# First routed feed-forward of a two-layer perceiver: from scattering token rows into expert slots to gathering them by a list of tokens

## The chip, the cores and the metric

One core of one Trainium2 chip. The time is device microseconds (us) of one execution. The kernel before takes 1811.53 us, the median of 3 runs (1811.32 to 1815.54). The profile comes from one execution of its own, of 1807.29 us.

## The reference

The input x is 64 batches x 32 tokens x 256 features (2048 tokens), the context is 64 x 257 x 256. Six residual steps follow one another: a cross attention (causal), a self attention with rotary positions, a routed feed-forward, and then a second cross attention, self attention and routed feed-forward. The change lies in the third step and in the start of the fourth:

```python
# third step; x has been layer-normed, 2048 rows of 256
logits = x_flat @ router_w.T + router_b          # 32 experts
routed_idx = jnp.argmax(logits, axis=-1)         # one expert per token
h = jax.nn.relu(x_flat @ w1 + b1)                # 256 -> 64, per expert
y = jax.nn.relu(h @ w2 + b2)                     # 64 -> 256, per expert
out = y_all[routed_idx, jnp.arange(n)]           # added to x
# fourth step: cross attention of x to the context, 16 heads of 64
```

## The kernel before

The token matrix `X` stays in SBUF as 16 tiles of 128 rows. Each step of the reference is a block of five instruction streams (PE, DVE, ACT, POOL, SP) that is closed by a barrier of all engines. Semaphores order the streams inside a block, and each engine works through its stream in the order in which the code lists it.

`routed_ffn0` is made of two blocks. The first one (tags `L0fr`, lines 865 to 1045) layer-norms X into `XN`, which has a 257th column with the token's row number, and routes it in 4 passes of 4 tiles: PE turns the tiles and makes the logits, DVE finds the largest of 32 (`route`), PE multiplies the one-hots of the chosen experts with a triangle of ones and with ones (`ranks`), and DVE adds the results up (`counted`): the rank of each token among those of its expert. Then DVE turns the number of tokens of each expert into its first tile of 128 slots (`TB`, by doubling steps), adds rank and first slot (`POS`, lines 994 to 999), and lists the expert of each of the 48 slot tiles (`GE`, `EF`, `E32`, lines 1001 to 1005). SP has filled the DRAM tensor `x_slots` with zeros meanwhile (line 870) and loaded the weights of all experts `W0` (line 873). POOL waits for the zeros and for `POS` and scatters the 16 tiles of `XN` into their slots, one indirect DMA for each tile (line 1044).

The second block (tags `L0fe`, lines 1048 to 1203) goes over the 48 slot tiles two at a time, 24 units. SP loads a unit into one of 6 buffers `XS` (line 1079), PE turns it (`turn`, line 1095), DVE copies it out of PSUM (line 1148), and PE makes the hidden layer (`hidden`, line 1110) with weights that DVE has copied from `W0` by the tile's expert (`first_weights`, line 1141). ACT applies the first relu (line 1183), PE makes the output (`out`, line 1119), ACT applies the second relu into one of 4 buffers `Y` (line 1191). PE orders its work as turn(u), hidden(u-1), out(u-2). DVE works out from the 257th column where each slot's row belongs, empty slots going to rows of their own (lines 1151, 1157), and POOL scatters each tile to `y_rows` in DRAM, in the order of tokens (line 1202). After the loop ACT and DVE split the key weights of the next step into two parts (`wk_parts`, lines 1193 and 1169), SP waits for the last scatter and loads `y_rows` in 4 parts (line 1085), and DVE adds them to X (line 1174).

The third block is `cross_attention` (tags `L1x`, lines 1240 to 1706): 8 passes of 256 rows of X (2 tiles), and in each pass 8 batches of context. In a pass PE makes the queries (line 1366), turns them to the context's space (line 1380), and makes for each batch the scores (line 1342 into `pS`), the turned probabilities (line 1406) and the mixed context (line 1342 into `pM`), one batch ahead. DVE has for each batch four row maxima (1557), four scalings (1575), two splits (1564) and one addition (1545), and in the third batch of a pass the layer norm of the next pass. POOL has per batch a subtraction from the context (`shift_ctx`, 1690), then the low part of the next turned context (`ctx_t_rest`, 1683), then the low part of this context (1674). At the block's start the layer norm of pass 0 comes first on DVE (line 144).

## Time and profile before

| | us |
|---|---|
| median of 3 runs | 1811.53 |
| lowest, highest | 1811.32, 1815.54 |
| the profiled execution | 1807.29 |
| its span in the profile | 1805.2 |
| PE busy in the span | 1547.3 (86%) |
| DVE, ACT, POOL busy | 940.4 (52%), 753.5 (42%), 601.3 (33%) |
| mean granted TensorE clock, of full | 0.932 |

All positions below are microseconds from the start of the span. Of the 1805.2 us, the routing block lies at 243.7 to 304, the loop over slot tiles at 306 to 390, the cross attention at 391 to about 1128. A line of the timeline gives a start, the busy time, the engine, the line of the kernel, the operation with output and inputs, the shapes and the count, and in brackets the idle time before it with what ended it. "issue" there is time in which the engine waited for nothing that the profile shows.

### The profile page before, as it was taken

The page shows a single profiled execution, that of the slowest core. Times are in us where ns is not written, and L with a number is a line of the kernel's source. Part 1 is how long each engine was busy: PE and PEld are TensorE (multiplying, and loading weights), DVE is VectorE, ACT ScalarE, POOL GpSimd, SP SyncE. Part 2 cuts the span into 40 slices and gives each one's busy share as a digit, 9 for nine tenths or more (in the row PEclk, how much of TensorE's full clock was granted, in tenths as well). Part 3 has the DMA queues.
Part 4 walks back from the last instruction along what each step waited for, and adds up shares of the span by engine and source line. Part 5 has one row for each costly group of instructions (what it writes and reads, how often), then busy time and mean ns, then how long its engine had stood idle before and what let it go on. Part 6 is the DMA issues. An engine that isn't in the chain of part 4 may idle for free. (4 is left out here: it accounts for less than half of the span.)

```text
span 1805.2 us, 35953 instructions
## 1 busy us (share of the span) xinstructions
PE 1547.3 (86%) x12206; PEld 1139.4 (63%) x12207; DVE 940.4 (52%) x2564; ACT 753.5 (42%) x1668; POOL 601.3 (33%) x589
## 2 busy tenths in 40 slices
PE   5999761948999999999999997795469999999997
PEld 3655551837888878787878785464335665566554
DVE  2578753537575757676757573576412222222222
ACT  4664430436666666666666663552111111111111
POOL 3467513744333334342424241453601111111111
PEclk9999965969999999999999998896579999999999
DMA  7000056632222122121212121933941111111110
GB/s 228 27 3 2 2 146 226 196 117 73 60 59 59 58 58 63 53 67 50 73 44 73 44 74 32 386 116 124 400 173 24 21 23 21 23 21 23 20 23 12
DMA packets 118824, 148.91 MB, mean 82 GB/s; under 512 B 18754, under 2 KB 106946, under 8 KB 116674
## 3 DMA queue, kind: packets, MB, share of 16 engines
q1 hardware_dynamic: 108498, 129.74, 23.2%
q0 software_dynamic: 10224, 17.78, 4.3%
q8 instruction: 67, 1.10, 0.2%
q14 instruction: 35, 0.29, 0.1%
HBM read 99.88 MB, written 47.61 MB: 82 GB/s over the span
## 5 line engine op out<-in xcount | busy, mean ns | idle before, releaser
L1342 PE MATMUL L1x_pS<-L1x_ctx_t_parts,L1x_queries_to_context 128*128 128x258 f32 x1536 | 212.0, 288 | 13.2 <-DVE L1x_probs L1575 12.2
L1342 PEld LDWEIGHTS L1x_pS<-L1x_ctx_t_parts,L1x_queries_to_context 128*128 128x128 f32 x1536 | 197.2, 191 | 19.4 <-DVE L1x_probs L1575 8.5
L1342 PE MATMUL L1x_pM<-L1x_qt_parts,L1x_ctx_parts 128*128 128x512 f32 x768 | 196.5, 404 | 14.2 <-DVE L1x_qt_parts L1564 12.6
L1683 POOL TENSOR_TENSOR L1x_ctx_t_parts<-L1x_ctx_t,L1x_ctx_t_parts 128x514 fp32r<-128x514 f32 x64 | 76.6, 1197 | 388.4 <-ACT L1x_ctx_t_parts L1641 388.4
L2175 POOL DMA_INDIRECT out<-L1fe_y,L1fe_rows x39 | 60.6, 1555 | 428.0 <-DVE L1fe_y L2223 406.6
L2157 ACT ACTIVATE all_x<-L1fe_pG 128x512 f32<-128x512 f32 x78 | 46.6, 597 | 336.7 <-PE L1fe_pG L2104 336.7
L1342 PEld LDWEIGHTS L1x_pM<-L1x_qt_parts,L1x_ctx_parts 128*128 128x128 f32 x768 | 140.2, 188 | 54.5 <-DVE L1x_qt_parts L1564 17.6
L1654 ACT ACTIVATE L1x_pS<-L1x_pS,L1x_neg_max 128x257 f32<-128x257 f32 x256 | 114.8, 449 | 100.7 <-DVE L1x_neg_max L1557 94.5
L2127 PE MATMUL L1fe_pY<-L1f_w_experts,all_x 128*128 x624 | 144.9, 385 | 9.3 <-ACT all_x L2165 9.2
L2104 PE MATMUL L1fe_pG<-L1f_w_experts,all_x 128*128 x312 | 148.6, 599 | 1.2 <-DVE all_x L2185 1.2
L2104 PE MATMUL L1fe_pU<-L1f_w_experts,all_x 128*128 x312 | 149.4, 601 | 0.1
L2216 DVE COPY all_x<-L1fe_pH 128x512 f32<-128x512 f32 x39 | 27.0, 692 | 226.1 <-PE L1fe_pH L2114 226.1
L2127 PEld LDWEIGHTS L1fe_pY<-L1f_w_experts,all_x 128*128 128x128 f32 x624 | 115.3, 190 | 32.5 <-issue 18.4
L1564 DVE TENSOR_TENSOR L1x_qt_parts<-L1x_pA,L1x_qt_parts 128x512 fp32r<-128x512 f32 x128 | 87.1, 686 | 72.6 <-ACT L1x_qt_parts L1613 72.6
L1557 DVE TENSOR_REDUCE L1x_neg_max<-L1x_pS 128x1 f32<-128x257 f32 x256 | 106.1, 419 | 26.8 <-PE L1x_pS L1342 26.8
L1575 DVE TENSOR_SCALAR L1x_probs<-L1x_pS,L1x_recips 128x256 f32<-128x256 f32 x256 | 112.2, 480 | 5.3 <-DVE L1x_recips L1571 0.5
L2104 PEld LDWEIGHTS L1fe_pU<-L1f_w_experts,all_x 128*128 128x128 f32 x312 | 57.4, 191 | 80.3 <-issue 79.5
L1674 POOL TENSOR_TENSOR L1x_ctx_parts<-L1x_ctx,L1x_ctx_parts 128x512 fp32r<-128x512 f32 x64 | 81.7, 1277 | 51.6 <-ACT L1x_ctx_parts L1647 51.6
L2104 PEld LDWEIGHTS L1fe_pG<-L1f_w_experts,all_x 128*128 128x128 f32 x312 | 59.6, 192 | 60.5 <-issue 58.6
L725 POOL TENSOR_TENSOR L_s<-L_s,L_mx 128x512 f32<-128x512 f32 x48 | 53.1, 1123 | 118.6 <-DVE L_mx L587 118.2
L1515 DVE SCALAR_TENSOR_TENSOR L1x_queries_to_context<-L1x_pS,L1x_queries_to_context 128x256 fp32r<-128x256 f32 x160 | 57.1, 417 | 62.8 <-ACT L1x_queries_to_context L1599 61.9
L1690 POOL TENSOR_TENSOR L1x_ctx<-L1x_ctx,L1x_ctx_last_rows 128x512 f32<-128x512 f32 x64 | 82.5, 1289 | 0.0
(257 smaller groups left out, 2909.8 us busy)
## 6 DMA issues: line engine op xcount, KB each, us to landing
x_slots<-L_zeros SPq DMA_DIRECT2D x1, 20800.0 KB, 56.0
L1x_ctx_t<-in_ctxT SPq DMA_DIRECT2D x64, 257.0 KB, 2.7
L1x_ctx<-in_ctx SPq DMA_DIRECT2D x64, 256.0 KB, 2.7
L1f_w_experts<-in_ffn_gu SPq DMA_DIRECT2D x8, 2048.0 KB, 20.1
L1x_ctx_last_rows<-in_ctx_last SPq DMA_DIRECT2D x64, 128.0 KB
L1f_w_experts<-in_ffn_d SPq DMA_DIRECT2D x8, 1024.0 KB, 17.3
x_slots<-L0fr_zeros SPq DMA_DIRECT2D x1, 6168.0 KB, 27.6
L0fe_xs<-x_slots SPq DMA_DIRECT2D x24, 257.0 KB, 3.1
```

Of the source, the lines that this page charges most:

```text
L1342: mm = nc.tensor.matmul(out, lhs(x), rhs(y), start=(first and n == 0), stop=(last and n == len(PARTS) - 1))
L1515: ins = nc.vector.scalar_tensor_tensor(out=Gr[:, 1, m, :, h * L:(h + 1) * L], in0=src, scalar=XD ** -0.5, in1=Gr[:, 0, m, :, h * L:(h + 1) ...
L1557: nc.vector.tensor_reduce(NM[:, i, t:t + 1], pS[t][:, 0:SK], AX.X, ALU.max, negate=True).then_inc(s_nm, 1)
L1564: nc.vector.tensor_tensor(PTr[:, 1, k, :], pA[k][:, :], PTr[:, 0, k, :].bitcast(F32), ALU.subtract).then_inc(s_plo, 1)
L1575: nc.vector.tensor_scalar(PRv[:, i, t, :], pS[t][:, 0:KT * P], RC[:, i, t:t + 1], None, ALU.mult).then_inc(s_p, 1)
L1654: nc.scalar.activation(pS[t][:, 0:SK], pS[t][:, 0:SK], ACT.Exp, bias=NM[:, i, t:t + 1], accum_out=SM[:, i, t:t + 1]).then_inc(s_e, 1)
L1674: nc.gpsimd.tensor_tensor(CXr[:, i, 1], CX[:, i, :, :], CXr[:, i, 0].bitcast(F32), ALU.subtract).then_inc(s_cxl, 1)
L1683: nc.gpsimd.tensor_tensor(CTr[:, i, 1, :, 0:SK], CT[:, :, :], CTr[:, i, 0, :, 0:SK].bitcast(F32), ALU.subtract).then_inc(s_ctl, 1)
L1690: nc.gpsimd.tensor_tensor(CX[:, i, :, :], CX[:, i, :, :], CL[:, i, :].unsqueeze(1).to_broadcast([P, KT, D]), ALU.subtract).then_inc(s_cxd, 1)
L2104: mm = nc.tensor.matmul(bank[n][:, :], XST[:, i, k, :], W[:, bass.ds(e * WE + (k * 2 * F1 + off + n * 512), 512)], start=(k == 0), stop=(k ...
L2127: mm = nc.tensor.matmul(pY[:, :], HT[:, f, :], W[:, bass.ds(e * WE + (GU + f * D), D)], start=(f == 0), stop=(f == FT1 - 1))
L2175: pool.indirect_dma_start(out, bass.IndirectOffsetOnAxis(ap=ID[:, t:t + 1], axis=0), Y[:, t % 2, :], None, bounds_check=P + TOK - 1, oob_i ...
```

## The change

- The zeros in `x_slots`, the scatter of `XN` into slots, the 257th column and DVE's two small operations per unit (`pad_rows`, `rows_known`) go away. `x_rows0` in DRAM takes a row of zeros and the 2048 rows of `XN` in their own order, stored by SP after each pass.
- DVE splits the rank of a token into a tile within its expert's tiles and a row within it (`own_rank`: five operations per pass), POOL makes from the row a one-hot of 128 columns times the token's number (`OHP`, 16 operations), DVE makes from the tile a one-hot of 48 columns (`OHT`, two operations), and PE multiplies the two over the 16 tiles of tokens into one PSUM bank (`token_list`, 16 products). The result `ID` is the token of each of the 48 x 128 slots, 0 for an empty one, which is the row of zeros.
- POOL gathers each of the 48 slot tiles from `x_rows0` by an indirect DMA in front of the loop's work, up to 6 units ahead. The two blocks become one.
- SP stores the outputs of each unit as they are, by slots, into `y_slots0`, with one plain DMA per unit.
- `wk_parts` is split by DVE in front of the loop and not behind it.
- The next block fetches the outputs: POOL gathers two tiles per pass of X by the slot of each token (`gather_y`), DVE adds them (`add_y`). Those of pass 0 come in front of its layer norm; the other seven pairs follow within the batches of pass 0.

```diff
+            def _(sp):
+                ...
+                sp.wait_ge(s_zr, 1)
+                sp.dma_start(xr[0:1, :], ZR[:, :]).then_inc(s_xd, 16)
+                rows = xr[1:1 + TOK, :].rearrange("(t p) d -> p t d", p=P)
+                for c in range(PASSES):
+                    sp.wait_ge(s_xn, c * TPC + TPC)
+                    sp.dma_start(rows[:, own(c), :], XN[:, own(c), :]).then_inc(s_xd, 16)
+                for u in range(N):
+                    sp.wait_ge(s_ye, u + 1)
+                    sp.dma_start(ys[2 * u * P:(2 * u + 2) * P, :].rearrange("(j p) d -> p j d", p=P), Y[u % YB][:, :, :]
+                                 ).then_inc(s_ys[u % YB], 16)
...
+                def token_list():
+                    for t in range(TILES):
+                        pe.wait_ge(s_oht, 1 if t < TILES - TPC else 2)
+                        pe.wait_ge(s_ohp, t + 1)
+                        mm = nc.tensor.matmul(pI[:, 0:TILES0], OHP[:, t, :], OHT[:, t, :], start=(t == 0),
+                                              stop=(t == TILES - 1))
+                    mm.then_inc(s_li, 1)
...
+                def own_rank(c):
+                    dve.wait_ge(s_rd, c + 1)
+                    step(nc.vector.tensor_tensor(SX[:, own(c), :], RK[:, own(c), :], OH[:, own(c), :], ALU.mult))
+                    step(nc.vector.tensor_reduce(RO[:, own(c)], SX[:, own(c), :], AX.X, ALU.add))
                     step(nc.vector.tensor_tensor(
+                        GH[:, own(c), :], RO[:, own(c)].unsqueeze(2).to_broadcast([P, TPC, TILES - 1]),
+                        TH[:, 1:TILES].unsqueeze(1).to_broadcast([P, TPC, TILES - 1]), ALU.is_ge))
+                    step(nc.vector.tensor_reduce(HI[:, own(c)], GH[:, own(c), :], AX.X, ALU.add))
+                    nc.vector.scalar_tensor_tensor(out=LO[:, own(c)], in0=HI[:, own(c)], scalar=-float(P),
+                                                   in1=RO[:, own(c)], op0=ALU.mult, op1=ALU.add).then_inc(s_lo, 1)
...
+                step(nc.vector.tensor_tensor(TX[:, :, :], first.unsqueeze(1).to_broadcast([P, TILES, NE0]), OH[:, :, :],
+                                             ALU.mult))
+                step(nc.vector.tensor_reduce(T0[:, :], TX[:, :, :], AX.X, ALU.add))
+                tiles_onehot(0, TILES - TPC)
+                own_rank(PASSES - 1)
+                tiles_onehot(TILES - TPC, TILES)
...
+                dve.wait_ge(s_li, 1)
+                nc.vector.tensor_copy(ID[:, :], pI[:, 0:TILES0]).then_inc(s_id, 1)
...
+                dve.wait_ge(nxt.wk_split, 1)
+                nc.vector.tensor_tensor(nxt.wk_parts[:, 1, :, :], nxt.wk, nxt.wk_parts[:, 0, :, :].bitcast(F32),
+                                        ALU.subtract).then_inc(nxt.wk_split, 1)
...
+                        nc.gpsimd.tensor_scalar(OHP[:, t, :], pre.rows[:, :], LO[:, t:t + 1], pre.row_no[:, t:t + 1],
+                                                ALU.is_equal, ALU.mult).then_inc(s_ohp, 1)
+                pool.wait_ge(s_xd, 16 * (PASSES + 1))
+                pool.wait_ge(s_id, 1)
+                for t in range(TILES0):
+                    u, j = t // 2, t % 2
+                    if j == 0 and u >= PB:
+                        pool.wait_ge(s_t, u - PB + 1)
+                    pool.indirect_dma_start(XS[u % PB][:, j, :], None, xr,
+                                            bass.IndirectOffsetOnAxis(ap=ID[:, t:t + 1], axis=0)
+                                            ).then_inc(s_xs[u % PB], 16)
...
@@ cross_attention @@
+                        if is_first(c) and b > 0:
+                            add_y(b)
...
+                def add_y(n):
+                    rows = slice(n * XTP, (n + 1) * XTP)
+                    dve.wait_ge(s_yr[n % NY], 16 * XTP * (n // NY + 1))
+                    nc.vector.tensor_tensor(X[:, rows, :], X[:, rows, :], YR[:, n % NY, :, :], ALU.add).then_inc(s_ya, 1)
+
+                add_y(0)
+                dve.wait_ge(s_ya, 1)
                 layer_norm_dve(nc, dve, X, 0, s, ln, XTP)
...
                         shift_ctx(gb, i, c * (XB // 2) + b // 2)
+                        if is_first(c) and b + 1 < XB:
+                            gather_y(b + 1)
...
+                def gather_y(n):
+                    wait(pool, s_ya, n - NY + 1)
+                    for t in range(XTP):
+                        pool.indirect_dma_start(YR[:, n % NY, t, :], None, w.y_slots,
+                                                bass.IndirectOffsetOnAxis(ap=w.slots[:, n * XTP + t:n * XTP + t + 1], axis=0)
+                                                ).then_inc(s_yr[n % NY], 16)
+
+                gather_y(0)
                 layer_norm_pool(nc, pool, 0, s, ln, XTP)
```

## Rows read from the trace of the kernel before

**Rows 1.** Stretches: window, length, busy PE, PEld, DVE, ACT, POOL, clock, DMA, GB/s.

```profile
281.70:309.00 27.30, 0.00 (x0) 0.00 (x0) 2.98 (x5) 0.00 (x0) 16.27 (x16) 0.50 0.49 170
309.00:372.60 63.60, 62.27 (x384) 49.48 (x384) 33.45 (x118) 29.11 (x73) 42.76 (x44) 0.98 0.59 183
372.60:391.40 18.80, 0.00 (x0) 0.00 (x0) 7.21 (x6) 1.80 (x2) 5.08 (x4) 0.52 0.45 146
```

**Rows 2.** Timeline (start, busy, engine, line ...), DVE and POOL ending the routing.

```profile
275.36 0.66 DVE L982 TENSOR_TENSOR L0fr_more_than<-L0fr_counted,L1w_mixed_context 128x480 f32<-128x480 f32 x1
...
278.41 0.69 DVE L994 SCALAR_TENSOR_TENSOR L0fr_rank_of<-L0fr_first_tile,L0fr_rank_of 128x512 f32<-128x512 f32 x1
...
279.86 0.69 DVE L998 TENSOR_REDUCE L0fr_slot_f<-L0fr_slot_masked 128x16 f32<-128x512 f32 x1
...
280.67 1.69 DVE L1001 TENSOR_TENSOR L0fr_tile_past<-L1w_mixed_context,L0fr_first_tile 1x1488 f32<-1x1488 f32 x1
281.66 1.76 POOL L1044 DMA_INDIRECT x_slots<-L1w_mixed_context,L0f_slots  x1 [25.81 <-DVE L0f_slots L999]
```

**Rows 3.** Timeline, from the last scatter of rows to the first turned unit.

```profile
301.57 0.97 POOL L1044 DMA_INDIRECT x_slots<-L1w_mixed_context,L0f_slots  x1 [0.30 <-issue]
...
309.08 1.30 PE L1095 MATMUL L0fe_pX<-all_ident,L0fe_xs 128*128 128x128 f32 x5 [34.97 <-DMA L0fe_xs<-x_slots]
```

**Rows 4.** Timeline, end of the loop and what follows it.

```profile
365.94 0.60 PE L1095 MATMUL L0fe_pX<-all_ident,L0fe_xs 128*128 128x128 f32 x4
...
372.01 0.60 ACT L1191 ACTIVATE L0fe_y<-L0fe_pY 128x512 f32<-128x512 f32 x1 [0.68 <-PE L0fe_pY L1119]
...
374.43 2.29 DVE L1169 TENSOR_TENSOR L1w_wk_parts<-L1w_mixed_context,L1w_wk_parts 128x2048 fp32r<-128x2048 f32 x1 [6.89 <-ACT L1w_wk_parts L1193]
375.39 2.17 POOL L1202 DMA_INDIRECT y_rows<-L0fe_y,L0fe_rows  x1 [0.30 <-issue]
...
380.33 2.01 SPq L1085 DMA_DIRECT2D L1w_mixed_context<-y_rows  x4
...
388.84 1.23 DVE L1174 TENSOR_TENSOR all_x<-all_x,L1w_mixed_context 128x1024 f32<-128x1024 f32 x1 [0.23 <-DMA L1w_mixed_context<-y_rows]
...
391.38 0.75 DVE L144 BATCH_NORM_STATS2 L1x_ln_stats<-all_x 128x6 f32<-128x256 f32 x2 [1.32 <-PEq L63]
```

**Rows 5.** Timeline, DVE in the routing passes 2 and 3.

```profile
266.30 0.29 DVE L926 TENSOR_TENSOR L0fr_logits<-L0fr_pL,L1w_mixed_context 128x128 f32<-128x128 f32 x1 [1.10 <-PE L0fr_pL L892]
...
270.34 0.29 DVE L926 TENSOR_TENSOR L0fr_logits<-L0fr_pL,L1w_mixed_context 128x128 f32<-128x128 f32 x1 [0.45 <-PE L0fr_pL L892]
...
275.04 0.29 DVE L945 TENSOR_TENSOR L0fr_rank_of<-L0fr_pC,L0fr_counted 128x128 f32<-128x128 f32 x1
```

**Rows 6.** Groups of POOL by shape: line, tiles, count | busy, mean ns | idle before.

```profile
L2175 POOL DMA_INDIRECT out<-L1fe_y,L1fe_rows x39 | 60.6, 1555 | 428.0 <-DVE L1fe_y L2223 406.6 <-issue 21.5
L725 POOL TENSOR_TENSOR L_s<-L_s,L_mx 128x512 f32<-128x512 f32 x48 | 53.1, 1123 | 118.6 <-DVE L_mx L587 118.2
L1202 POOL DMA_INDIRECT y_rows<-L0fe_y,L0fe_rows x48 | 47.8, 997 | 28.5 <-ACT L0fe_y L1191 14.7 <-issue 13.4 <-DVE L0fe_rows L1157 0.3
L166 POOL TENSOR_TENSOR L_ln_var_eps<-L_ln_mean_var,all_eps 128x4 f32<-128x4 f32 x12 | 2.4, 201 | 17.2 <-DVE L_ln_mean_var L148 17.2
```

**Rows 7.** Landing: of L1044's scatters; then DMA issues of L1079 (count, KB, us).

```profile
DMA to landing us min/median/max: 2.4/2.7/6.0
...
L0fe_xs<-x_slots SPq DMA_DIRECT2D x24, 257.0 KB, 3.1
```

**Rows 8.** Waits of POOL, 430 to 500: engine, line, for whom, us, times, longest.

```profile
POOL L1x_ctx_t_parts L1683 <- ACT L1x_ctx_t_parts L1641: 17.1, 7, 3.9
```

**Rows 9.** Timeline, PE in pass 0: a plain batch, then the third batch, with layer norm.

```profile
435.92 3.04 PE L1342 MATMUL L1x_pM<-L1x_qt_parts,L1x_ctx_parts 128*128 128x512 f32 x12
442.81 3.05 PE L1342 MATMUL L1x_pM<-L1x_qt_parts,L1x_ctx_parts 128*128 128x512 f32 x12
450.27 3.04 PE L1342 MATMUL L1x_pM<-L1x_qt_parts,L1x_ctx_parts 128*128 128x512 f32 x12 [0.67 <-DVE L1x_qt_parts L1564]
```

More of the change, by code:

```diff
@@ L796, in __init__ @@
         self.iota, self.before = a.sb("iota", [P, NE0]), a.sb("before", [P, P])
-        self.thresholds, self.pads = a.sb("thresholds", [P, TILES]), a.sb("pad_rows", [P, TILES0])
-        self.tile_no = a.sb("tile_no", [1, TILES0])
-        self.xn = a.sb("xn", [P, TILES, XE])
+        self.thresholds, self.tile_no = a.sb("thresholds", [P, TILES]), a.sb("tile_no", [P, TILES0])
+        self.rows, self.row_no = a.sb("rows", [P, P]), a.sb("row_no", [P, TILES])
+        self.xn = a.sb("xn", [P, TILES, D])
         self.loaded = sem("tables_loaded")
@@ L803, in __init__ @@
                       (self.iota[:, :], dram["iota32"]), (self.before[:, :], dram["before"]),
[L804 to L805 removed]
+                      (self.thresholds[:, :], dram["thresholds"]), (self.tile_no[:, :], dram["tile_no0"]),
+                      (self.rows[:, :], dram["iota128"]), (self.row_no[:, :], dram["row_no"])]
         self.all_loaded = 16 * len(self.loads)
@@ new lines, in routed_ffn0 @@
+        ONE = sb("ones", [P, P])
+        ZR = sb("zeros", [1, D])
+        XTR = [sb(f"xt_routed{i}", [P, KT, CH]) for i in range(2)]
+        LG = sb("logits", [P, TPC, NE0])
+        M8 = sb("max8", [P, TPC, 8])
+        I8 = sb("idx8", [P, TPC, 8], U32)
+        IF = sb("idx", [P, TPC])
+        OH = sb("onehot", [P, TILES, NE0])
+        CP = sb("counted", [P, TILES + 1, NE0])
+        RK = sb("rank_of", [P, TILES, NE0])
+        SX = sb("rank_masked", [P, TILES, NE0])
+        RO = sb("own_rank", [P, TILES])
@@ new lines, in routed_ffn0 @@
+        GE = sb("tile_past", [1, TILES0, NE0 - 1])
+        EF = sb("tile_expert_f", [1, TILES0])
+        ST = sb("ln_stats", [P, TILES, 6])
+        MV = sb("ln_mean_var", [P, TILES, 2])
+        VE, RS, NS = (sb("ln_" + k, [P, TILES]) for k in ("var_eps", "rstd", "shift"))
+        EP, MH = sb("eps", [P, TILES]), sb("minus_half", [P, TILES])
+        XS = [sb(f"xs{i}", [P, 2, D]) for i in range(PB)]
+        W1 = [sb(f"w1_{i}", [P, 2, KT * H0 + 1]) for i in range(YB)]
+        XT = [sb(f"xt{i}", [P, 2, KT, P]) for i in range(2)]
@@ new lines, in routed_ffn0 @@
+        Y = [sb(f"y{i}", [P, 2, D]) for i in range(YB)]
+        GROUPS = ((0, TPC), (TPC, 2 * TPC), (2 * TPC, TILES))
+        s_w0, s_one, s_zr, s_xd = sem("experts_loaded"), sem("ones_made"), sem("zeros_made"), sem("x_rows_stored")
+        s_c, s_ms, s_mv, s_ve, s_rs, s_nb, s_xn = (sem(k) for k in (
+            "constants", "ln_stats", "ln_moments", "ln_var_eps", "ln_rstd", "ln_shift", "xn"))
+        s_xt, s_xte, s_lg = sem("x_routed_transposed"), sem("xt_routed_ready"), sem("logits")
+        s_oh, s_rk, s_rd, s_st = sem("onehot"), sem("ranks"), sem("ranks_out"), sem("step")
@@ new lines, in routed_ffn0 @@
+        s_lo, s_ohp, s_oht, s_li = sem("rank_rows"), sem("row_onehots"), sem("tile_onehots"), sem("list")
+        s_id, s_e, s_pos = sem("tokens_known"), sem("experts_known"), sem("slots_known")
+        s_xs = [sem(f"rows_gathered{i}") for i in range(PB)]
+        s_wc = sem("first_weights_copied")
+        s_ys = [sem(f"y_stored{i}") for i in range(YB)]
+        s_t, s_te, s_h, s_hr = sem("x_transposed"), sem("xt_ready"), sem("hidden"), sem("hidden_ready")
+        s_y, s_ye = sem("y_projected"), sem("y_ready")
@@ new lines, in routed_ffn0 @@
+        bank = [a.ps(f"bank{i}", [P, 512]) for i in range(8)]
+        pT = [[bank[2 * i + k] for k in range(KT)] for i in range(2)]
+        pL = [bank[4 + i][:, 0:TPC * NE0].rearrange("p (t e) -> p t e", t=TPC) for i in range(2)]
+        pC = [bank[6 + i][:, 0:2 * TPC * NE0].rearrange("p (n t e) -> p n t e", n=2, t=TPC) for i in range(2)]
+        pI = bank[0]
+        pX = [bank[1 + i][:, :].rearrange("p (j k t) -> p j k t", j=2, k=KT) for i in range(2)]
+        pH = [bank[3 + i][0:H0, 0:2 * P].rearrange("p (j t) -> p j t", j=2) for i in range(2)]
@@ L1297, in cross_attention @@
         s_y, s_xb, s_x = sem("out_projected"), sem("bias_added"), sem("x_updated")
+        YR = OT[:, :, :].rearrange("p (i t) d -> p i t d", t=XTP)
+        NY = FT // XTP
+        s_yr = [sem(f"y_gathered{i}") for i in range(NY)]
+        s_ya = sem("y_added")
         pS = [ps(f"pS{j}", [P, 512]) for j in range(RT4)]
```

607 lines of the change are left out of this document (264 added, 343 removed).

## The prediction

> **What bounds the kernel now.** The chain of work that ended last reaches back only to the final feed-forward and says nothing of this stage, so I read the table of busy time by stretches first, then the timeline at its edges. Three neighbouring stretches matter. From 281.7 to 309.0 PE does nothing and POOL is busy for 16.27 us with 16 scatters; from 309.0 to 372.6 PE is busy for 62.27 of 63.6 us; from 372.6 to 391.4 PE is idle again [rows 1]. So the third step is a serial lead-in (route, scatter, load), a loop, and a serial lead-out (last scatters, load, add). In the lead-in, DVE's work on ranks and slots ends in the scatters, whose first starts at 281.66 [rows 2]; the last starts at 301.57 and the first unit is turned at 309.08 [rows 3]. In the loop PE sets the pace: from turn 0 at 309.08 to turn 23 at 365.94 are 23 units, 2.47 us each [rows 3, 4]. POOL needs nearly the same, two scatters of 0.97 us with 0.30 us between them, 2.54 us a unit [rows 3]. In the lead-out the last relu ends at 372.61, SP issues the loads at 380.33, DVE's last addition ends at 390.07, and the layer norm of the cross attention starts at 391.38 [rows 4]. This last start is what I compute; from there on the kernel is the same but for pass 0.
>
> **Up to the first gather.** The 16 scatters, their landing and a barrier fall away, and what takes their place is the list. DVE gets five operations per pass (own_rank). Its 128x128 operations take 0.29 us [rows 5], the three smaller ones some 0.2 us (the cast of 16 columns and its like are the nearest; an estimate), with the waits between them 1.3 us for a pass. The first of them falls into a pause of 1.10 us and costs 0.2, the second into one of 0.45 and costs 0.85, the third has almost no pause: 2.2 us together [rows 5]. So L982 starts at 277.6 instead of 275.36, and the first tiles are known 3.05 us later (278.41 - 275.36), at 280.6 [rows 2]. Then come two operations over 512 columns, 0.69 + 0.03 us each, to 282.1 [rows 2]; one small one and the one-hot of 576 columns (0.69 x 576/512 = 0.78), to 283.1; own_rank of the last pass, 1.3 us, to 284.4. Of POOL's 16 one-hots the last 4 lie on the path. No row has this operation on POOL. Between 0.20 us for 4 columns and 1.12 us for 512 [rows 6] a line gives 0.43 for 128, with gaps 0.5: 2.0 us for four, to 286.4, with ends of 0.8 and 4.5 us. DVE's operation of 1.69 us (L1001) runs beside them, with two inputs in SBUF. What such a neighbour does to POOL shows in the first scatter: it starts inside L1001 and takes 1.76 us instead of 0.97, its end lying 1.06 after the end of L1001 [rows 2]; I add 1.0 us (0 to 1.7). The product's last term, its release, DVE's copy of 48 columns and POOL's start: 0.8 us. The first gather starts at 288.2 (range 285.5 to 292). The other twelve products, PE being idle, hide behind own_rank of the last pass and POOL's one-hots; the stores of the token rows hide too, as the last rows are normed by about 266 and no zeros of 6 MB stand ahead of them.
>
> **The gathers and the loop.** No row shows a gather. The nearest is the scatter of as many rows of 1 KB, 0.97 + 0.30 = 1.27 us of POOL [rows 3]; an accumulating scatter takes 1.555 us [rows 6], 1.86 with the gap; below, I see no reason against 1.1. I take 1.27. Then 47 gathers to the start of the last take 59.7 us, a little more than PE's 2.47 x 23 = 56.9, so POOL sets the pace. The split of the key weights moves in front of the loop: EF, the slots and it stand on DVE behind the copy of the list, so its 2.29 us fall on POOL's second and third gather. In the trace the same operation runs from 374.43 to 376.72, and the indirect DMA that starts inside it takes 2.17 us [rows 4], 1.2 more than the others, and ends 0.84 after it. I take 1.9 us for the larger overlap (0 to 2.3). DVE's first weights come after it too, at about 294, which PE makes up for, being the faster of the two. The last gather starts at 288.2 + 59.7 + 1.9 = 349.8 and lands 2.7 us after its start, as the scatters do (2.4 to 6.0) [rows 7]: 352.5. From turn 23 to the end of the last relu are 6.67 us (372.61 - 365.94) [rows 4]: 359.2. DVE's pad_rows and rows_known leave a unit; they were beside other work and give nothing. The stores on SP hide in the loop: one issue per unit, four buffers deep.
>
> **Lead-out.** The last store takes as long as a load of the same size, 3.1 us [rows 7], with its release 3.2: 362.4; the barrier 1.3 us (390.07 to 391.38) [rows 4]: 363.7. Then in the next block, ahead of everything: two gathers (1.27 us to the second's start), landing 2.7, addition of 512 columns 0.7, release 0.1, together 4.8: the layer norm starts at 368.5 instead of 391.38 [rows 4], 22.9 us earlier.
>
> **Pass 0 of the cross attention** gets 7 pairs of gathers on POOL and 7 additions on DVE. On POOL a pair (2.54 us) stands right behind shift_ctx, ahead of ctx_t_rest, which waits for ACT there anyway: 17.1 us in 7 batches, 2.4 each [rows 8]. So the cover is nearly exact, and what is queued behind (both low parts of the context) is needed a batch later; I cost it at nothing, and if the cover were gone it would be 14 x 1.27 = 17.8. On DVE an addition takes 0.7 us. How much of such extra work comes through is seen in the third batch, where the layer norm adds about 1.1 us of DVE: the step from one mixed context to the next is 7.46 us (442.81 to 450.27) against 6.89 (435.92 to 442.81), 0.57 more [rows 9]. Half comes through, so 7 x 0.7 x 0.5 = 2.4 us (0 to 4.9).
>
> **Sum.** -22.9 + 2.4 = -20.5 us. The profiled execution had a span of 1805.2 and a time of 1807.29, 4.2 below the median of 1811.53; I take the difference over to both: a span of 1784.7, a profiled time of 1786.8, a median of 1791.0.
>
> **A rule against a row.** The two stalls above (1.0 and 1.9 us) are from rows in which POOL's indirect DMA stretches beside DVE's operation with two SBUF inputs [rows 2, 4]. The Trainium skill, "SBUF — State Buffer", section "Who interferes with whom", says that such an operation takes the read side of the port that DVE shares with GpSimd, and infers that making descriptors is spared by it, as that needs the write side. By the inference the 1.9 us would be nothing and the sum -22.4. The trace does not agree with the inference here, 2.17 against 0.97 us; an indirect DMA also reads its list of rows.
>
> **Rivals.** (a) No cover is missing and no collision costs: without the 1.0, the 1.9 and the 2.4 it is -25.8, 1785.7. For it speaks that all three are placed by estimate. (b) The rows arrive slowly. With 6144 slots and 2048 tokens 4096 reads, two thirds, go to the same row of zeros; nothing in the trace reads one address so often. The stretches show that the volume itself is no trouble: 183 GB/s in the loop, about as much as after the change [rows 1]. If a unit took 3.0 us instead of 2.54, 24 x 0.46 = 11 us are lost: 1802. (c) The gathers for y hold up pass 0 wholly: POOL's wait of 2.4 us is under the pair's 2.54, and low parts come late at every batch: +17.8 of which nothing is hidden, 1808.8, no change. Against it: a batch of lead. (d) Slower: a gather costs POOL more than a scatter. At 1.86 us (the accumulating scatter's rate) 47 x 0.59 = 27.7 us are added in the loop, 0.6 at the block's start, and each pair in pass 0 is 1.3 longer than its cover, up to 9, say 3: +31.3 - 20.5 = +10.8, 1822. It turns from gain to loss at 20.5/47 = 0.44 us more per gather, 1.71. Against it: the rows of 1.555 us do an addition that a gather does not. The same sign has POOL's one-hot, if comparison with operands from SBUF runs far slower there than addition; at 4 us each the 16 of them end 40 us late. That is also the case in which the change does not do what it says, as the list would then take longer than the scatter.
>
> **Chances.** The forecast, 1787 to 1798, 0.60; (a) 0.15; (b) 0.12; (c) 0.05; (d) with the slow one-hot 0.08. 0.3% of the time, 5.4 us, is about what a measurement of this kernel can tell from no change. Forecast, (a) and (b) lie below 1806: faster 0.87; (c) is the same, 0.05; (d) slower, 0.08. The range of 8 in 10 takes in the forecast's case, (a) and (b): 1784 to 1803.
>
> **What would show it.** Each step has its mark in the trace after: the first gather near 288; gathers 1.27 us apart, with one or two near 290 stretched to 2 us or more; PE waiting for gathered rows in nearly every unit; the last relu near 359; the cross attention's layer norm near 368.5; the mixed contexts of pass 0 some 0.3 us further apart than 6.89. Gathers 1.8 us apart would show (d), gathers at 1.27 with PE's turns further apart (b), a PE that waits for the low parts of the context in pass 0 (c). The forecast is wrong first of all where a gather's cost or landing is, as it counts 47 times.

## The result and the profile after

The kernel after takes 1803.58 us (median of 11 runs, 1798.62 to 1810.34), the kernel before 1811.32 (11 runs beside them); the ratio is 0.9957, 95% interval 0.9941 to 0.9973. So it is faster by 7.7 us (4.9 to 10.7), where 20.5 were forecast: 1791.0 was predicted and 1803 was the end of the range.

The stretches of the changed kernel in its own profile (span 1808.5 us), columns as in [rows 1]:

```profile
284.50:303.60 19.10, 7.10 (x33) 6.97 (x33) 11.99 (x32) 0.00 (x0) 11.34 (x10) 0.50 0.05 15
303.60:343.70 40.10, 38.52 (x227) 30.72 (x228) 17.71 (x45) 15.91 (x41) 30.35 (x33) 0.89 0.68 177
343.70:379.40 35.70, 27.63 (x159) 19.39 (x157) 9.88 (x25) 13.21 (x32) 11.91 (x13) 1.00 0.88 141
379.40:388.80 9.40, 0.00 (x0) 0.00 (x0) 0.71 (x2) 0.00 (x0) 1.90 (x2) 0.56 0.39 126
```

The lead-out is as short as meant, 9.4 us where 18.8 were [rows 1]. The lead-in is shorter too, 19.1 where 27.3 were, though not by as much as forecast: the first gather comes late (below). But the loop takes 75.8 us instead of 63.6, and the third line tells where: in the last 35.7 us PE is busy 27.6, the DMA engines 0.88, and yet only 141 GB/s move, against 183 at a share of 0.59 in the loop before [rows 1]. Engines that are busier and move less are not held up by the volume. PE's granted clock is at its full level in this stretch (1.00), so the loss is not the clock's either. The timeline of PE (the turns, line 952) and the landing of the gathers (line 1207) show the same:

```profile
357.14 0.66 PE L952 MATMUL L0f_bank<-all_ident,L0f_xs 128*128 128x128 f32 x4 [0.86 <-DMA L0f_xs<-x_rows,L0f_token_of_slot]
361.08 0.66 PE L952 MATMUL L0f_bank<-all_ident,L0f_xs 128*128 128x128 f32 x4 [1.14 <-DMA L0f_xs<-x_rows,L0f_token_of_slot]
365.29 0.66 PE L952 MATMUL L0f_bank<-all_ident,L0f_xs 128*128 128x128 f32 x4 [1.43 <-DMA L0f_xs<-x_rows,L0f_token_of_slot]
```

```profile
L1207 POOL DMA_INDIRECT L0f_xs<-x_rows,L0f_token_of_slot x48: 945/949/2712, 297.3 to 358.3; - x48
...
DMA to landing us min/median/max: 2.9/4.1/13.5
```

Turns are 3.9 and 4.2 us apart here, 2.5 for most of the first two thirds. POOL issues on time (949 ns each, the last at 358.3), but what it issues lands up to 13.5 us later; the longest landing of a scatter was 6.0 [rows 7].

In this one execution PE's granted clock was at its lower level (0.50) from 250 to the first turn, and the stage began 2.86 us later than before (246.58 against 243.72). So that neither is taken for an effect of the change, positions are read from a second execution of the same kernel (the first experiment), whose stage began at 243.69. Its list and first gathers, to be held against the forecast of a first gather at 288.2:

```profile
283.34 7.06 PE L943 MATMUL L0f_bank<-L0f_tile_onehot,L0f_row_onehot 128*128 128x48 f32 x32 [7.85 <-DVE L0f_tile_onehot L1052]
284.61 4.83 POOL L1199 TENSOR_SCALAR L0f_row_onehot<-L1w_mixed_context,L0f_rank_row 128x128 f32<-128x128 f32 x4 [4.66 <-DVE L0f_rank_row L1046]
284.92 1.69 DVE L1124 TENSOR_TENSOR L0f_tile_past<-L1w_mixed_context,L0f_first_tile 1x1488 f32<-1x1488 f32 x1
290.51 0.21 DVE L1128 CAST L0f_token_of_slot<-L0f_bank 128x48 uint32<-128x48 f32 x1 [3.90 <-PE L0f_bank L943]
...
291.62 1.22 POOL L1207 DMA_INDIRECT L0f_xs<-x_rows,L0f_token_of_slot  x1 [2.17 <-DVE L0f_token_of_slot L1128]
292.72 2.28 DVE L1136 TENSOR_TENSOR L1w_wk_parts<-L1w_mixed_context,L1w_wk_parts 128x2048 fp32r<-128x2048 f32 x1
293.14 2.71 POOL L1207 DMA_INDIRECT L0f_xs<-x_rows,L0f_token_of_slot  x1 [0.30 <-issue]
296.15 0.95 POOL L1207 DMA_INDIRECT L0f_xs<-x_rows,L0f_token_of_slot  x1 [0.30 <-issue]
```

POOL's last four one-hots take 4.83 us; in the pass before, four take 3.21. The first of the four alone takes 2.50 us instead of 0.80. DVE's operation of 1.69 us on `L0f_tile_past` starts 0.3 us behind it, and the difference is as long as that operation:

```profile
284.61 2.50 POOL L1199 TENSOR_SCALAR L0f_row_onehot<-L1w_mixed_context,L0f_rank_row 128x128 f32<-128x128 f32 x1 [4.66 <-DVE L0f_rank_row L1046]
```

The gather beside the split of the key weights takes 2.71 us, one alone 0.95. The lead-out of that execution:

```profile
374.55 0.60 ACT L1179 ACTIVATE L0f_y<-L0f_bank 128x512 f32<-128x512 f32 x1 [1.24 <-PE L0f_bank L976]
...
379.15 0.94 POOL L1731 DMA_INDIRECT L1x_heads_t<-y_slots,L1w_ffn_slots  x1 [25.72 <-POOLq L63]
380.39 0.94 POOL L1731 DMA_INDIRECT L1x_heads_t<-y_slots,L1w_ffn_slots  x1 [0.30 <-issue]
...
383.96 0.69 DVE L1598 TENSOR_TENSOR all_x<-all_x,L1x_heads_t 128x512 f32<-128x512 f32 x1 [14.90 <-DMA L1x_heads_t<-y_slots,L1w_ffn_slots]
384.69 0.75 DVE L144 BATCH_NORM_STATS2 L1x_ln_stats<-all_x 128x6 f32<-128x256 f32 x2
```

and the mixed contexts of pass 0 in the first profile, as in [rows 9] (there 6.89 and 7.46 us apart, here 7.63 and 8.43):

```profile
432.50 3.03 PE L1354 MATMUL L1x_pM<-L1x_qt_parts,L1x_ctx_parts 128*128 128x512 f32 x12
440.13 3.05 PE L1354 MATMUL L1x_pM<-L1x_qt_parts,L1x_ctx_parts 128*128 128x512 f32 x12 [0.84 <-DVE L1x_qt_parts L1580]
448.56 3.04 PE L1354 MATMUL L1x_pM<-L1x_qt_parts,L1x_ctx_parts 128*128 128x512 f32 x12 [1.65 <-DVE L1x_qt_parts L1580]
```

### The profile page after: what moved, and what is told of

Read it like the earlier page. It is cut to its first block and busy times, and to the rows that moved or that the text cites. A ratio compares the mean times of both kernels' runs of the same rounds, so it can differ in the third digit from the quotient of the medians.

```text
span 1808.5 us, 35973 instructions
## 1 busy us (share of the span) xinstructions
PE 1565.9 (87%) x12238; PEld 1155.0 (64%) x12239; DVE 940.4 (52%) x2544; ACT 753.1 (42%) x1668; POOL 615.5 (34%) x606
```

## The experiments

### The same kernel again, empty slots spread, all slots on one row, one-hots on DVE

By the reference's routing of this input 33 of the 48 slot tiles hold at least one token; the last 15 hold none. So the late gathers read the row of zeros 128 times each, the first 33 some 66 times each on average. The theory: reads of one row get in each other's way (the prediction's rival (b)). Its rival: gathers and stores together are too much traffic.

**The same kernel once more**, without an edit.

> The changed kernel again, nothing edited, for a second profile. Its first profile shows TensorE's granted clock at its lower level through the whole routing stage (the logits of passes 2 and 3, 16 products, take 3.62 us), where the profile of before has it back at full level from pass 2 on (1.97 us). If this is the change's own doing, the second profile shows 3.62 us again. If it differs from execution to execution, it may show 1.97 us, and the list's products (32 matmul records, 7.06 us) become near 4 us. In both cases the last seven units of the loop are 3.3 to 4.2 us apart, and the time is within 0.3% of 1803.6.

Measured: 1802.46 us, ratio 0.9957 (0.9944 to 0.9971), span 1800.6. The clock was as in the kernel before, with 1.97 instead of 3.62 us for the 16 products of a late pass's logits, so the lower level in the routing belongs to the first execution and not to the change. The list did not get shorter with it, 7.06 us again where 4 were expected. The slow turns are there as before: the last eight steps from turn to turn are 3.0 to 4.2 us, and the last gather lands 15.1 us after its issue. From 353 to 360 PE's granted clock is low here (0.52), and two of these turns wait for no row, but the last one waits for its own, as in the first profile, where the clock was full.

**Empty slots spread over 128 rows of zeros**, each slot reading the row of its own partition (the zeros that are stored and the tokens' numbers change to match, not shown):

```diff
-        xr = nc.dram_tensor("x_rows0", (1 + TOK, D), F32, kind="Internal").ap()
+        xr = nc.dram_tensor("x_rows0", (P + TOK, D), F32, kind="Internal").ap()
...
-                nc.vector.tensor_copy(ID[:, :], pI[:, 0:TILES0]).then_inc(s_id, 1)
+                nc.vector.tensor_scalar(ID[:, :], pI[:, 0:TILES0], pre.row_no[:, TILES:TILES + 1], None, ALU.max
+                                        ).then_inc(s_id, 1)
```

> Empty slots read 128 different rows of zeros (slot's partition number) in place of one and the same row; the index is made by a maximum in the copy of the list, so that no operation is added. Theory 'one row': 33 of the 48 slot tiles hold tokens, the last 15 are empty, and reading one row of DRAM 128 times per gather holds the DMA engines up. Then the units of the loop stay 2.5 us apart to the end, the landing of the last gathers falls from 13.5 to about 3 us, the last relu comes 10 to 11 us earlier than in the changed kernel, and the time is about 1793. Rival 'traffic': gathers and stores of 256 KB per unit together are too much for the engines; then the last units stay 3.3 to 4.2 us apart and the time stays at 1803.

Measured: 1792.77 us, ratio 0.9906 (0.9885 to 0.9927), 9.7 below the kernel with the single row. The landing of its gathers, and then the DMA queues from 345 to 372 (q0 carries the indirect DMAs): first of this kernel, then of the same kernel with the single row.

```profile
DMA to landing us min/median/max: 2.6/3.2/4.6
```

```profile
q0 software_dynamic: 482, 1.31, 21.3%
```

```profile
q0 software_dynamic: 546, 1.45, 70.8%
```

The last figure of a queue's line is its share of 16 engines over 27 us: 0.213 x 432 / 482 = 0.19 us for a packet with the reads spread, 0.708 x 432 / 546 = 0.56 with the single row. A packet (2.7 KB on average, so more than one row) takes three times as long when most of the rows read are one and the same kilobyte. SP's stores land at most 3.9 us after their issue, against 17.0 with the single row. PE waits for no gathered row behind 340, and the last turns are 2.52 us apart. As many bytes are gathered and stored as before, so the volume was no trouble; the rival falls. How few rows would do between 1 and 128 was not tried.

**All slots on one row.** The list is multiplied by zero, so no token is computed.

```diff
-                nc.vector.tensor_copy(ID[:, :], pI[:, 0:TILES0]).then_inc(s_id, 1)
+                nc.vector.tensor_scalar(ID[:, :], pI[:, 0:TILES0], 0.0, None, ALU.mult).then_inc(s_id, 1)
```

> Leaves out the list: the index of every slot is 0, so all 48 gathers read the one row of zeros (the products and the copy stay, the output is not the reference's). Theory 'one row': every unit is 3.6 to 4.2 us apart from the point at which the six buffers are used up, the last relu comes 15 to 25 us later than in the changed kernel. Rival 'traffic': no change against the changed kernel.

Measured: one execution of 1826.96 us. From the first gather to the end of the last relu it is 105.8 us, against 83.5 with the single row for empty slots and 72.3 with 128 rows. The first 15 steps from turn to turn are 3.1 to 4.8 us, but for two of 11.5 and 10.1; the last eight are 2.5. In the two long ones PE waits for ACT, and ACT for a free buffer of Y, that is for a store, though the stores read no row of zeros:

```profile
349.46 0.60 ACT L1179 ACTIVATE L0f_y<-L0f_bank 128x512 f32<-128x512 f32 x1 [9.53 <-DMA y_slots<-L0f_y]
```

The stores land up to 34.9 us after their issue. So part of this loss comes through the stores, and part while PE's granted clock is at its lower level (0.50 from 350 to 370); behind the pauses PE finds rows that landed meanwhile. The expected last relu, 15 to 25 us later, came 22.2 later; a steady step of 3.6 to 4.2 us did not. Landing of the gathers, and the queue from 310 to 340 (0.84 x 480 / 769 = 0.52 us for a packet):

```profile
DMA to landing us min/median/max: 3.8/10.5/19.3
```

```profile
q0 software_dynamic: 769, 2.10, 84.0%
```

**The last four one-hots on DVE**, on top of the spread rows (POOL's loop over them gets shorter and PE's wait moves to them, not shown):

```diff
+                for t in range(TILES - TPC, TILES):
+                    nc.vector.tensor_scalar(OHP[:, t, :], pre.rows[:, :], LO[:, t:t + 1], pre.row_no[:, t:t + 1],
+                                            ALU.is_equal, ALU.mult).then_inc(s_ohd, 1)
```

> As the kernel with spread rows of zeros, and the last four one-hots of rows are made by DVE (some 0.2 us each) and not by POOL (0.78 us each alone, 4.83 us for the four beside DVE's 1.69 us operation). Theory 'POOL ends the list': the list ends 2 to 3 us earlier, and the first gather with it; time 2 us under the other kernel, 1791. Rival 'products end the list': the 32 matmul records run from 289.05 to 296.11, 0.22 us each without a gap, so PE's own time ends the list: gain under 0.5 us while TensorE's clock is at its lower level.

Measured: 1795.77 us, ratio 0.9911 (0.9889 to 0.9932), no gain. The list still takes 7.06 us: PE's 32 product instructions run at 0.22 us each, at the granted clock's lower level (0.50 in the stretch). This profile has the lower level in the routing passes as the first one had (16 products of the logits in 3.62 us), so its first gather, 50.80 us after the stage's start, is to be held against the 50.76 there; the pair without that comes below.

### The split of the key weights back behind the loop, and PE kept busy

**The split back behind the loop**, on top of the spread rows:

```diff
-                dve.wait_ge(nxt.wk_split, 1)
-                nc.vector.tensor_tensor(nxt.wk_parts[:, 1, :, :], nxt.wk, nxt.wk_parts[:, 0, :, :].bitcast(F32),
-                                        ALU.subtract).then_inc(nxt.wk_split, 1)
...
                     if u + 1 < N:
                         first_weights(u + 1)
+                dve.wait_ge(nxt.wk_split, 1)
+                nc.vector.tensor_tensor(nxt.wk_parts[:, 1, :, :], nxt.wk, nxt.wk_parts[:, 0, :, :].bitcast(F32),
+                                        ALU.subtract).then_inc(nxt.wk_split, 1)
```

> The kernel with the empty slots spread over 128 rows of zeros, and the split of the key weights put back behind the loop of gathers. Everything is computed. In the spread kernel the second gather takes 2.7 us, as it runs beside that split, against 0.95 for the others. Theory (the collision costs what it shows, POOL sets the loop's start): the second gather takes 0.95 us, every later one starts 1.8 us earlier after the first, DVE's first weights come 2.3 us earlier, the cross attention's layer norm starts 1.5 to 2 us earlier after the stage's start, and the time is 1.8 us under the spread kernel's 1792.8, near 1791. Rival (PE sets the loop at 2.5 us a unit and catches up anyway, or the split behind the loop collides with a gather for y in turn): the second gather is short, but the layer norm starts no earlier, 1792 to 1793.

Measured: 1789.22 us, ratio 0.9889 (0.9868 to 0.9910), the fastest here. The two kernels' intervals overlap, so the trace decides: the second gather takes 0.98 us instead of 2.71, and the cross attention's layer norm starts 128.29 us after the stage's start instead of 129.79, 1.5 us earlier. So POOL sets when the loop starts: the first turn comes 4.40 us behind the first gather instead of 6.17. It doesn't set the pace behind that. In the kernel with the spread rows PE is busy for all 20 us from 340 to 360, a unit takes it 2.52 us, and POOL, at 2.50, never waits for a buffer; PE can't make up for a late start. The medians are 3.6 us apart, of which the stage accounts for 1.5.

```profile
293.52 1.22 POOL L1208 DMA_INDIRECT L0f_xs<-x_rows,L0f_token_of_slot  x1 [2.26 <-DVE L0f_token_of_slot L1128]
295.04 0.98 POOL L1208 DMA_INDIRECT L0f_xs<-x_rows,L0f_token_of_slot  x1 [0.30 <-issue]
```

**PE kept busy** ahead of the list (36 transposes) and behind it (26), on top of that:

```diff
+                def keep_busy(n):
+                    for _ in range(n):
+                        nc.tensor.transpose(bank[3][:, 0:P], g["ident"][:, :], g["ident"][:, :])
...
                 ranks(PASSES - 1)
+                keep_busy(36)
                 token_list()
+                keep_busy(26)
```

> The kernel before it in this call (empty slots spread, key weights split behind the loop), and PE is given work in its idle time ahead of the list and behind it: 36 and 26 transposes of the identity matrix into a bank that nobody reads. Everything is computed. Theory (the 16 list products take 7.1 us because PE had stood idle and its clock was granted at the lower level): the products take 4 us or less, and the first gather starts 2 to 3 us earlier after the stage's start; the first units' hidden layers take 1.1 instead of 2.0 us; the time is 3 us under the other's, near 1788. Rival 1 (the list waits for POOL's last one-hots, 0.78 us each, and not for the products): products shorter, first gather at most 1 us earlier, time within 1 us of the other. Rival 2 (the lower clock has another cause than PE's idleness, or the added transposes delay the products): no gain or a loss of 1 to 3 us.

Measured: 1800.90 us, ratio 0.9950 (0.9931 to 0.9969), slower than without. In the stage itself next to nothing moves: the first gather starts 47.81 us after the stage's start (48.02 without) and the layer norm 128.78 (128.29).

```profile
281.15 6.87 PE L947 MATMUL L0f_bank<-L0f_tile_onehot,L0f_row_onehot 128*128 128x48 f32 x32 [2.72 <-DVE L0f_tile_onehot L1058]
282.42 4.82 POOL L1206 TENSOR_SCALAR L0f_row_onehot<-L1w_mixed_context,L0f_rank_row 128x128 f32<-128x128 f32 x4 [4.71 <-DVE L0f_rank_row L1052]
```

The clock did rise, to 0.81 from 280 to 284, but POOL's last one-hot ends at 287.24 and the list at 288.02: now POOL holds it, and PE idles between the last products. The rest is lost elsewhere. From the eighth pass's first mixed context (1035.19 without, 1034.45 with) to the layer norm of the last feed-forward (1236.26 and 1245.21) are 201.1 and 210.8 us, in code that is the same in both. The granted clock lies otherwise there: in the five stretches of 20 us from 1140 to 1240 it is 0.74, 0.84, 0.99, 0.87, 0.67 without, and 0.66, 0.83, 1.00, 1.00, 0.53 with the dummy work. In the ten profiles without dummy work, of all kernels here, the same stretch takes 200.6 to 203.9 us. Why the dummy work lengthens it was not tried.

**Both sides of the list**: DVE's one-hots with the split behind the loop, without and then with the dummy work.

> Empty slots spread over 128 rows of zeros, key weights split behind the loop, and the last four one-hots of a row made by DVE instead of POOL. Everything is computed. With POOL's one-hots the list's last product could only come after POOL's last one-hot, and the first gather started 48.0 us after the stage's start, with PE's clock at its lower level and with dummy work on PE alike (list 7.07 and 6.87 us). Theory (two limits lie within 1 us of each other there: POOL's four one-hots, stretched to 4.8 us, and 32 products at 0.22 us each at the lower clock): DVE's one-hots alone bring nothing, list 7.06 us and first gather 47.5 to 48.5 us after the stage's start where routing runs at the clock it had before, 1789 as without them. Rival (POOL's one-hots alone set it): list shorter than 5 us, first gather 3 us earlier, 1786.

> The other kernel of this call with dummy work on PE in its idle time as well (36 transposes ahead of the list, 26 behind it). Everything is computed. Theory (two limits): only now the list gets short, 4 us instead of 7, and the first gather starts 44.5 to 45.5 us after the stage's start, 3 us earlier than with either change alone; the cross attention's layer norm 125.5 instead of 128.3 us after it. Rival (the products are no limit, it is DVE's copy and POOL's start, or the release): list short, but first gather above 47 us. The time itself is less sure: with the dummy work alone the stage was no slower, but the first self attention, 850 us later, ran 9 us longer at a lower granted clock and the kernel took 1800.9. If that was chance of the runs, this kernel takes 1786; if the moved work shifts the clock's dips there each time, it takes near 1797 again.

Measured: 1791.23 us, ratio 0.9888 (0.9869 to 0.9907), without; 1797.70, ratio 0.9937 (0.9922 to 0.9951), with. The lists of the two:

```profile
286.07 7.06 PE L947 MATMUL L0f_bank<-L0f_tile_onehot,L0f_row_onehot 128*128 128x48 f32 x32 [7.86 <-DVE L0f_tile_onehot L1056]
```

```profile
280.25 5.93 PE L951 MATMUL L0f_bank<-L0f_tile_onehot,L0f_row_onehot 128*128 128x48 f32 x32 [2.74 <-DVE L0f_tile_onehot L1062]
```

| last one-hots on | dummy work on PE | list | first gather after stage's start |
|---|---|---|---|
| POOL | no | 7.07 | 48.02 |
| POOL | yes | 6.87 | 47.81 |
| DVE | no | 7.06 | 48.01 |
| DVE | yes | 5.93 | 46.86 |

Two limits lie side by side, as stated: either edit alone brings 0.2 us or nothing, both together 1.2. The size was off, 1.2 instead of 3: the granted clock fell from 1.00 to 0.50 within the first two us of the list. The layer norm starts 127.52 us after the stage's start with dummy work and 128.50 without, where 125.5 was expected. The longer stretch from the eighth pass to the last feed-forward comes back too, 210.7 us with dummy work (1030.57 to 1241.22) and 203.1 without (1036.39 to 1239.53). Found in both kernels with dummy work and in none of the ten profiles without, it is hardly chance, but its cause stays open.

### What pass 0 of the cross attention pays for

From the layer norm to the second pass's first mixed context it is 126.39 us before (391.38 to 517.77); 129.95 and 130.90 in the two executions of the changed kernel, 131.31 with the rows spread. The expectations count one batch further, 6.8 us more. But the part ahead of the first mixed context differs from profile to profile, 36.3 to 39.0 us among the kernels with the change. So the cost is read from the first to the eighth mixed context of pass 0, before and in the second execution of the changed kernel:

```profile
429.11 2.96 PE L1342 MATMUL L1x_pM<-L1x_qt_parts,L1x_ctx_parts 128*128 128x512 f32 x12
...
478.27 3.15 PE L1342 MATMUL L1x_pM<-L1x_qt_parts,L1x_ctx_parts 128*128 128x512 f32 x12
```

```profile
422.57 2.97 PE L1354 MATMUL L1x_pM<-L1x_qt_parts,L1x_ctx_parts 128*128 128x512 f32 x12
...
476.07 3.15 PE L1354 MATMUL L1x_pM<-L1x_qt_parts,L1x_ctx_parts 128*128 128x512 f32 x12
```

That is 49.16 and 53.50 us, 4.3 more, and in the nine profiles in which all pairs are gathered and added it lies between 53.48 and 53.51.

**Gathers kept, additions cut to one column** for the seven later pairs, most of whose y is left out:

```diff
-                    nc.vector.tensor_tensor(X[:, rows, :], X[:, rows, :], YR[:, n % NY, :, :], ALU.add).then_inc(s_ya, 1)
+                    w_ = D if n == 0 else 1
+                    nc.vector.tensor_tensor(X[:, rows, 0:w_], X[:, rows, 0:w_], YR[:, n % NY, :, 0:w_], ALU.add).then_inc(s_ya, 1)
```

> The spread kernel, in which the seven later additions of y in pass 0 of the cross attention add one column instead of 512; so most of the second to eighth pair of y is left out of the result. POOL still gathers all of it. Pass 0 costs 3.6 to 4.5 us more in the changed kernel than before (from the cross attention's first layer norm to the same mixed context of the second pass 136.8 to 137.7 us, before 133.2). If DVE's additions cost it (7 of 0.7 us, 4.9 in sum), the stretch comes back to 134 or less. If POOL's gathers cost it, it stays at 136.5 to 137.5. If both share it, 135 to 136.

**Additions kept, the seven later gathers left out**, so that each addition adds the first pair's y again (not shown):

```diff
-                        if is_first(c) and b + 1 < XB:
-                            gather_y(b + 1)
```

> The spread kernel, in which the seven later gathers of y in pass 0 are left out and DVE adds the first pair's y each time, 512 columns as before; so the result has the wrong y in seven of eight pairs of tiles. If DVE's additions cost pass 0 its 3.6 to 4.5 us, the stretch from the first layer norm to the same mixed context of the second pass stays at 136.5 us or more. If POOL's gathers cost it, it falls to 134 or less, as before (133.2). If both share it, 135 to 136. The sum of what this kernel and the one with the gathers alone save should be 3.5 to 4.5 us if nothing else is new in pass 0.

Measured, first and eighth mixed context: with the gathers alone, then with the additions alone.

```profile
414.06 2.96 PE L1355 MATMUL L1x_pM<-L1x_qt_parts,L1x_ctx_parts 128*128 128x512 f32 x12
...
464.48 3.15 PE L1355 MATMUL L1x_pM<-L1x_qt_parts,L1x_ctx_parts 128*128 128x512 f32 x12
```

```profile
414.52 2.96 PE L1355 MATMUL L1x_pM<-L1x_qt_parts,L1x_ctx_parts 128*128 128x512 f32 x12
...
467.87 3.15 PE L1355 MATMUL L1x_pM<-L1x_qt_parts,L1x_ctx_parts 128*128 128x512 f32 x12
```

That is 50.42 and 53.35 us. Cutting the additions saves 3.1 of the 4.3, leaving out the gathers 0.1. (In the measure of the expectations, one batch beyond the second pass's first mixed context, it is 134.68 and 137.68 us: the second is what was expected if the additions cost it, the first lies between "additions" and "both", but in that measure the differences from profile to profile are as large as 2.7 us.) DVE's additions are the price. The last 1.1 us, in neither edit, have their place too: an addition cut to one column still takes DVE 0.52 to 0.78 us.

```profile
L1598 DVE TENSOR_TENSOR all_x<-all_x,L1x_heads_t x8: 693/1054/1159, 384.0 to 475.5; 128x512 f32<-128x512 f32 x8
```

```profile
L1600 DVE TENSOR_TENSOR all_x<-all_x,L1x_heads_t x8: 516/578/783, 375.4 to 464.0; 128x2 f32<-128x2 f32 x7, 128x512 f32<-128x512 f32 x1
```

The first of the eight stands alone ahead of the layer norm and takes 0.69 us. The other seven, within the batches, take 0.91 to 1.16 us whole, 7.3 together, and 4.1 together with one column: 3.2 us less of DVE, of which 3.1 are saved. Why they take 1.05 us there and not 0.69 is open; it isn't the gathers, as it is 1.05 without them too. Both kernels were run once.

## Why the prediction was wrong

All positions are those of the second execution of the changed kernel, which started level with the kernel before.

| | forecast | measured | off |
|---|---|---|---|
| first gather | 288.2 | 291.62 | +3.4 |
| from it to the last gather's start | 61.6 | 60.86 | -0.7 |
| last gather's start to the last turn | 2.7 | 15.19 | +12.5 |
| last turn to the end of the last relu | 6.67 | 7.48 | +0.8 |
| end of the last relu to the layer norm | 9.3 | 9.54 | +0.2 |
| pass 0, over before | 2.4 | 4.5 | +2.1 |

The sum is +18.3, so the second pass's first mixed context comes 2.2 us before its place in the kernel before (515.59 against 517.77) and not 20.5. The rest of the span was 2.4 us shorter than before (1285.0 against 1287.4), in code that is unchanged. The spans are 4.6 us apart, the medians 7.7; the rest of that lies between executions: the profiled one of before was itself 4.2 below its median.

**The step that failed** is "The last gather starts at 288.2 + 59.7 + 1.9 = 349.8 and lands 2.7 us after its start, as the scatters do". The scatters' landing was taken for gathers that read one row two thirds of the time. The mechanism stood among the rivals as (b), with nearly the right price (11 us for the loop; 83.5 - 72.3 = 11.2 measured, 9.7 in the medians), but with a chance of 0.12 and with the wrong evidence against it: 183 GB/s in the loop before speaks of volume, and the volume was never the limit. Its form was off too. Not each unit took 3.0 us; most of the first 15 ran at 2.5 and the last, whose tiles are nearly all empty, at up to 4.2. The prediction itself says that "nothing in the trace reads one address so often"; so no row could give the landing of such a read, and the scatters' was taken all the same. With it falls "the stores on SP hide in the loop": their landing went up to 15.1 us in the first profile and 17.0 in the second, and ACT waited 2.27 and 1.50 us for a free buffer of Y in the second. Of the 12.5 us, some 2 have another cause: with the rows spread the last turn still starts 4.8 us behind the last gather's start and not 2.7, as PE is the slower of the two.

That the measured median, 1803.6, lies near rival (b)'s 1802 is luck in part. (b) changes one term by 11 us; the first gather and pass 0 were off by 5.5 more, and the shorter rest of the span and the difference between executions took about as much back.

**The first gather, +3.4**, by terms. `own_rank` and the tile one-hots were right: the first 12 tiles are ready at 283.3 (283.1 forecast), the last ranks at 284.5 (284.4), and POOL starts at 284.61: +0.2. A one-hot costs POOL 0.80 us and not 0.5, the line through 4 and 512 columns of addition being a poor guide to a comparison with two operators: +1.2. The collision with DVE's operation of 1.69 us was 4.83 - 3.21 = 1.62 us, in the range of 0 to 1.7 but not 1.0: +0.6. No run moved that operation away, so that it is the cause rests on the timing alone; and an operation of 0.71 us with two inputs in SBUF (line 1106) that runs beside the one-hots of the pass before stretches none of them so. From POOL's last one-hot to the first gather are 2.18 us and not 0.8: +1.4; the copy's start comes 1.07 behind it and POOL 0.90 behind the copy's end. "The other twelve products, PE being idle, hide" held, but only just: at the lower clock their 24 instructions end at 283.34 + 24 x 0.22 = 288.6, POOL's last one-hot at 289.44. Nothing was left to win on either side alone.

**The gathers** cost 0.95 + 0.30 = 1.25 us where 1.27 was taken. That POOL sets the pace is wrong by a little, and was a misreading of the rows: 2.47 us a unit for PE is a mean over 23 steps of which the first is short, both units having been loaded together; the steady step was 2.52 in the kernel before already, more than two gathers' 2.50. In the kernel before:

```profile
309.08 1.94 PE L1095 MATMUL L0fe_pX<-all_ident,L0fe_xs 128*128 128x128 f32 x8 [34.97 <-DMA L0fe_xs<-x_slots]
...
360.91 0.60 PE L1095 MATMUL L0fe_pX<-all_ident,L0fe_xs 128*128 128x128 f32 x4
363.43 0.60 PE L1095 MATMUL L0fe_pX<-all_ident,L0fe_xs 128*128 128x128 f32 x4
```

The first line holds the turns of two units. So PE didn't wait for rows "in nearly every unit", and its reserve against a late start, which the prediction counts on for the first weights, was not there. The collision with the key weights cost 2.71 - 0.95 = 1.76 us (1.9 forecast). Here the measurement decides between the row and the page: the Trainium skill, "SBUF — State Buffer", section "Who interferes with whom", infers that descriptor making is spared by a DVE operation with two SBUF inputs; 2.71 against 0.95 us, and 0.98 with the split moved away, say that this indirect DMA is not spared.

**The lead-out** was right, 9.54 against 9.3 us. **Pass 0** had the right mechanism, with DVE's additions coming through and POOL's gathers covered, but both factors of the term were too small: an addition takes 1.05 us of DVE there and not 0.7, and of the 7.3 us of the seven 4.3 come through, 0.6 and not half. Between the mixed contexts that is 4.3 where 2.4 was forecast; the other 0.2 of the table lie ahead of the first.

## What to carry to other kernels

Let an indirect DMA that reads padding read it from many rows and not from one: here 128 rows of zeros, one for each slot of a tile, and one operation of 128x48 (`max` with the partition's number) in place of the cast turned 8.0 us gained into 17.7 (1802.46 and 1792.77 against 1810.48 for the kernel before). When a transfer's time is taken from a neighbour in the trace, ask also whether the addresses repeat as they do there; the sign in this profile was a high DMA share with few GB/s. Before one shortens a step, look what ends just behind it: here POOL's one-hots ended at 289.44 and PE's products at 290.40, and each edit alone brought 0.2 us or nothing. And before a term is taken as the price of one operation, look how long that operation takes beside the work it is put into: DVE's addition takes 0.69 us alone and 1.05 in pass 0.

## What was not expected of the hardware

- When all or most rows read are one row of 1 KB, a packet of the indirect DMA takes 0.52 to 0.56 us, against 0.19 with the rows spread, and other traffic is held up: the longest landing of a store was 3.9 us with the rows spread, 15.1 and 17.0 with one row for the empty slots, 34.9 with one row for all.
- POOL's comparison with a multiplication, 128x128 from SBUF, takes 0.80 us; the one that started 0.3 us ahead of DVE's operation on one partition with two SBUF inputs (1x1488, 1.69 us) took 2.50.
- DVE's addition of 128x512 from SBUF takes 0.69 us alone and 1.05 in pass 0 of the cross attention, with and without gathers on POOL; cut to 2 columns in all it takes 0.52 to 0.78 there.
- 62 transposes in PE's idle time changed the time in this stage by at most half a microsecond without DVE's one-hots, and went with 9.7 and 7.5 us more in unchanged code more than 750 us later.
